# One stage for a decoder layer's output projection, routing and experts: shared weights split inside the projection, two shared steps placed between the last rows' turns and ranks

## The edit

One block holds both parts. `OutputStage` has the body of `project_out_and_route` with its `step` cut into named pieces, and `project_out_and_feed_forward` calls them. The shared expert's first weights are loaded after the fourth and fifth step of the output stage's DMA queue and split in its steps 5 to 7, the low parts on GpSimd instead of VectorE. The two steps without projection are taken apart: their turns, logits and ranks stand among the lifts of shared steps 0 and 1, and each queue ends them by shared step 3. The ranking of the experts' token lists starts at shared step 5 instead of 0, and 25 shared steps instead of 20 are ahead of the first expert, so 39 instead of 44 are placed among the experts. The stored rows go out before the normalised ones. SBUF and PSUM places are laid over one another to fit both.

```diff
@@ -1222,9 +1211,10 @@
                             sp.wait_ge(half0.att_stored[s], 16 * (B * HEADS // 4 // 2))
                     load_att(b + 1, u)
                 if 1 <= n <= HALVES:
+                    sp.wait_ge(added, tiles)
+                    sp.dma_start(x1_dram[b1, u1], x[u1][:]).then_inc(x1_stored[u1], 16)
                     sp.wait_ge(normed, tiles)
                     sp.dma_start(row_dram[b1, u1][:, :, 0:D], xrow[:, u1]).then_inc(row_stored[u1], 16)
-                    sp.dma_start(x1_dram[b1, u1], x[u1][:]).then_inc(x1_stored[u1], 16)
                     if n + 1 < HALVES:
 
...
+                nc.scalar.activation(sd[:], mv[:, :, 1], ACT.Sqrt, bias=eps[:, 0:1]).then_inc(rooted, 1)
+                act.wait_ge(offset_set, n + 1)
+                if b:
+                    act.wait_ge(row_stored[u], 16 * b)
+                for j in range(4):
+                    nc.scalar.activation(xrow[:, u, j], x[u][:, j], ACT.Identity, bias=offset[:, j:j + 1], scale=rs[:, j:j + 1]).then_inc(normed, 1)
+
+            def take_xt(n):
+                b, u = divmod(n, 2)
+                if b:
+                    act.wait_ge(xt_stored[u], 16 * b)
+                for k in range(KD):
+                    act.wait_ge(turned, 4 * n + k + 1)
+                    nc.scalar.copy(xt[:, u, k], pt[k % 2][:]).then_inc(xt_done, 1)
+
+            def exponentials(n):
+                act.wait_ge(nmax_done, n + 1)
+                for j in range(4):
+                    nc.scalar.activation(ex[:, j], lg[:, j], ACT.Exp, bias=nmax[:, j:j + 1], accum_out=tot[:, j:j + 1]).then_inc(exped, 1)
+
+            def take_logits(n):
+                act.wait_ge(gated, n + 1)
+                if n:
+                    act.wait_ge(lt_turned, n)
+                nc.scalar.copy(lt[0:EXPERTS], pg[0:EXPERTS, :]).then_inc(gate_out, 1)
+
+            def take_order(n):
+                b, u = divmod(n, 2)
+                act.wait_ge(order_turned, n + 1)
+                if b:
+                    act.wait_ge(ord_stored[u], 32 * b)
+                nc.scalar.copy(ordt[:, u], pk[:, 0:HALF // 2]).then_inc(ordt_done, 1)
+
+            def step(n):
+                b, u = divmod(n, 2)
+                if n >= 1:
+                    normalise(n - 1)
+                    take_xt(n - 1)
                 if n >= 2:
...
-                    if n != 1:
-                        pe.wait_ge(gate_out, n - 1)
-                    for k in range(KD):
-                        pe.wait_ge(xt_done, 4 * (n - 1) + k + 1)
-                        last = nc.tensor.matmul(pg[0:EXPERTS, :], gate[:, k], xt[:, u1, k], start=(k == 0), stop=(k == KD - 1))
-                    last.then_inc(gated, 1)
-                if here:
-                    project(u, n, 3, False)
+            def turn_rows(n):
+                u = n % 2
+                if n == 0:
+                    pe.wait_ge(consts, 48)
+                pe.wait_ge(normed, 4 * n + 4)
+                for k in range(KD):
+                    if n or k >= 2:
+                        pe.wait_ge(xt_done, 4 * n + k - 1)
+                    for j in range(4):
+                        last = nc.tensor.transpose(pt[k % 2][:, j * P:(j + 1) * P], xrow[:, u, j, k * P:(k + 1) * P], ident[:])
+                    last.then_inc(turned, 1)
+
+            def gate_logits(n):
+                if n:
+                    pe.wait_ge(gate_out, n)
+                for k in range(KD):
+                    pe.wait_ge(xt_done, 4 * n + k + 1)
+                    last = nc.tensor.matmul(pg[0:EXPERTS, :], gate[:, k], xt[:, n % 2, k], start=(k == 0), stop=(k == KD - 1))
+                last.then_inc(gated, 1)
+
+            def turn_order(n):
+                pe.wait_ge(order_done, 4 * n + 4)
+                if n:
+                    pe.wait_ge(ordt_done, n)
+                for j in range(2):
+
+                    last = nc.tensor.transpose(pk[:, j * P:(j + 1) * P], order[:, 2 * j:2 * j + 2].rearrange("p j e -> p (j e)"), ident[:])
+                last.then_inc(order_turned, 1)
+
+            def turn_logits(n):
+                if n:
+                    pe.wait_ge(nmax_done, n)
+                pe.wait_ge(gate_out, n + 1)
+                for j in range(4):
+                    last = nc.tensor.transpose(pl[:, j * P:(j + 1) * P], lt[:, j * P:(j + 1) * P], ident[:])
...
+def project_out_and_feed_forward(nc, t, wo, ahead, half0, regions):
 
     CHUNKS = ((0, P), (P, P), (2 * P, INTER - 2 * P))
     TILE_PARTS = 2
     SHARED_STEPS = TILES * TILE_PARTS
-    BEFORE = 20
+    RANK_FROM = 5
+    BEFORE = RANK_FROM + 20
     ROUNDS = CAPACITY // 8
     RING13, RING2 = 6, 4
...
-        raw2 = sb("f_raw2", [P, 2, 3, D])
-        w13 = [sb(f"f_w13_{part}", [P, RING13, 2 * INTER], F32R) for part in ("high", "low")]
-        w2 = [sb(f"f_w2_{part}", [P, RING2, D], F32R) for part in ("high", "low")]
-        scratch = sb("f_scratch", [P, N // 2])
+        up = [ctx.enter_context(nc.psum_tensor(f"f_up{n}", [P, 2, 512], F32)) for n in range(2)]
+        px, ph, py, pz = psum("f_px"), psum("f_ph"), psum("f_py"), psum("f_pz")
+        kept, stage, over_rows, over_x, over_first, over_att, over_wo = regions
+        sup = [kept(f"f_sup_{part}", [P, TILE_PARTS, KD, 2 * INTER], F32R) for part in ("high", "low")]
+        xraw = kept("f_xraw", [P, 2, KD, P])
+        raw13 = [over_rows("f_raw13_0", [P, KD, 2 * INTER]), over_x("f_raw13_1", [P, KD, 2 * INTER])]
+        best, lists = over_x("f_best", [P, CAPACITY]), over_x("f_lists", [P, P])
+        xs = [over_att(f"f_xs_{part}", [P, 2, KD, P], F32R) for part in ("high", "low")]
+        out = OutputStage(nc, ctx, t, wo, ahead, half0, stage, ([up[0][:, n] for n in range(2)], [up[1][:, n] for n in range(2)], pz, px, py))
+        ident = out.ident
+        products, rows_of, first_x = over_first
+        sdown = [products(f"f_sdown_{part}", [P, TILE_PARTS, 3, D], F32R) for part in ("high", "low")]
+        silu = products("f_silu", [P, 2, INTER])
+        h = products("f_h", [P, 2, 3 * P])
...
-        best = sb("f_best", [P, CAPACITY])
-        lists = sb("f_lists", [P, P])
...
+        SUP_OF_STEP = {5: range(0, 3), 6: range(3, 6), 7: range(6, 8)}
...
@@ -1563,13 +1587,27 @@
                 half, j = divmod(tile, 4)
                 sp.dma_start(xraw[:, tile % 2], t["xt2"].rearrange("b u p k s -> (b u) p k s")[half, :, :, j * P:(j + 1) * P]).then_inc(x_in[tile % 2], 16)
 
+            step, all_stored = out.sync(sp)
+            for n in range(4):
+                step(n)
+            load13(0, t["sw13"][0])
+            step(4)
+            load13(1, t["sw13"][1])
+            step(5)
+            sp.wait_ge(out.xt_stored[0], 16)
             load_x(0)
-            load13(0, t["sw13"][0])
             load_x(1)
-            load13(1, t["sw13"][1])
-            sp.dma_start(ident[:], t["ident"]).then_inc(consts, 16)
+            step(6)
+            step(7)
+
+            sp.wait_ge(out.projected, TILES)
             load2(0, t["sw2"][0])
             load2(1, t["sw2"][1])
+            step(8)
+            sp.wait_ge(xs_low, 1)
+            load_x(2)
+            step(9)
+            all_stored()
             for half in range(2):
                 sp.dma_start(order[half * EXPERTS:(half + 1) * EXPERTS],
                              t["order"][:, 2 * half:2 * half + 2].rearrange("e b u s -> e (b u s)")).then_inc(order_in, 16)
@@ -1582,9 +1620,6 @@
                 load2(r, t["w2"][r])
             for i in range(STEPS):
                 tile, after, before = tile_begun(i + 1), routed(i + 1), routed(i - 2)
-                if i == 0:
-                    sp.wait_ge(xs_low, 1)
-                    load_x(2)
                 if tile is not None and tile + 2 < TILES:
                     sp.wait_ge(xs_low, tile + 1)
                     load_x(tile + 2)
...
@@ -1624,31 +1661,40 @@
                 if ahead is not None:
                     gather(ahead)
                 if expert is not None:
-                    scatter((ROUTED, expert), y_done, row_at, y[:, expert % 2])
+                    scatter((ROUTED, expert), y_done, row_at, y[expert % 2][:])
                 if ended is not None:
                     scatter((TILE_PART, ended), z_done, token_at, z[:, ended % 2])
 
+            def low_sup(part, k):
+                pool.wait_ge(sup_high, KD * part + k + 1)
+                nc.gpsimd.tensor_tensor(sup[1][:, part, k], raw13[part][:, k], sup[0][:, part, k].bitcast(F32), ALU.subtract).then_inc(sup_low, 1)
+
+            def low_sdown(part, c):
+                pool.wait_ge(sdown_high, 3 * part + c + 1)
+                rows = chunk_rows(c)
+                nc.gpsimd.tensor_tensor(sdown[1][rows, part, c], raw2[rows, part, c], sdown[0][rows, part, c].bitcast(F32), ALU.subtract).then_inc(sdown_low, 1)
+
+            add_bias = out.gpsimd(pool)
+            for n in range(5):
+                add_bias(n)
+            for n in range(5, 8):
+                add_bias(n)
```

(206 more changed lines are left out.)

139 lines of the change are left out of this document (30 added, 109 removed).

## The computation

```python
x = x + (out @ Wo + bo)                       # out: attention, 16 heads x 32
xf = layernorm(x).reshape(4096, 512)
scores = softmax(xf @ gate_w.T)               # 64 experts
gate_vals, idx = top_k(scores, 6)             # at most 128 tokens per expert, in token order
h = silu(xe @ w1.T) * (xe @ w3.T)             # per expert, inner width 352
routed = sum of gate_val * (h @ w2.T) over a token's experts
z = (silu(xf @ sw1.T) * (xf @ sw3.T)) @ sw2.T # shared expert, inner width 704
x = x + routed + z
```

## Baseline

| | |
|---|---|
| median of 3 runs | 1933.72 us (1927.38 to 1935.34) |
| the profiled execution | 1920.4 us, span 1918.6 us |
| PE busy, x10057 | 1787.7 us (93%) |
| PE weight load (PEld) | 1378.5 us (72%) |
| DVE busy | 1325.8 us (69%) |
| ACT busy | 1027.8 us (54%) |
| POOL busy | 875.8 us (46%) |
| DMA moved | 339.68 MB, mean 177 GB/s |
| first output projection matmul | at 876.93 us |
| first matmul of the shared expert | at 1060.71 us |

### Profiler output for the unedited kernel

How to read it: one execution, slowest core, us unless ns; L and a number is a source line. 1 busy time by engine, 2 the same in 40 slices (tenths; PEclk the granted TensorE clock), 3 DMA queues, 4 the chain that set the end, 5 groups by cost and what they waited for, 6 DMA issues and landing times. The chain is left out here.

```text
span 1918.6 us, 28023 instructions
## 1 busy us (share of the span) xinstructions
PE 1787.7 (93%) x10057; PEld 1378.5 (72%) x10057; DVE 1325.8 (69%) x2329; ACT 1027.8 (54%) x1909; POOL 875.8 (46%) x810
## 2 busy tenths in 40 slices
PE   5899987999999999998994899999999999999997
PEld 4688864555555555545662799999999999989996
DVE  7699835556656566544896886777777778777774
ACT  5555543565555555653754323665565566555653
POOL 3378787666666666533230123333433334333332
PEclk9899997999999999999997899999999999999998
DMA  6155655344334433325875724879888989988984
GB/s 213 43 177 170 202 165 148 76 89 102 84 78 99 91 91 79 81 71 194 312 255 184 212 43 105 262 239 286 265 243 270 277 235 275 264 249 244 272 255 82
DMA packets 169866, 339.68 MB, mean 177 GB/s; under 512 B 22432, under 2 KB 75424, under 8 KB 160096
## 3 DMA queue, kind: packets, MB, share of 16 engines
q1 hardware_dynamic: 143424, 280.09, 46.0%
q0 software_dynamic: 25600, 57.70, 14.6%
q10 hardware_dynamic: 704, 0.10, 0.0%
HBM read 240.32 MB, written 95.19 MB: 175 GB/s over the span
## 5 line engine op out<-in xcount | busy, mean ns | idle before, releaser
L863 DVE TENSOR_REDUCE c_mx<-c_unit 128x2 f32<-128x832 f32 x256 | 253.1, 1020 | 209.9 <-PE c_unit L1025 209.1
L947 ACT ACTIVATE c_e<-c_ps 128x512 f32<-128x512 f32 x416 | 244.8, 602 | 237.5 <-PE c_ps L1039 210.6
L1651 DVE TENSOR_TENSOR f_w_low<-f_raw,f_w_high 128x704 fp32r<-128x704 f32 x256 | 225.4, 927 | 58.1 <-ACT f_w_high L1780 58.1
L832 POOL TENSOR_TENSOR c_es<-c_e 128x512 f32<-128x512 f32 x128 | 167.6, 1334 | 160.9 <-ACT c_e L947 160.9
L1618 POOL DMA_INDIRECT out<-f_y,f_row_at x64 | 114.5, 1789 | 267.6 <-DMA out<-f_y,f_row_at 123.7
L115 POOL DMA_INDIRECT ahead_rows<-kv_scratch,ahead_rowidx x208 | 198.4, 954 | 58.3 <-issue 55.6
L1780 ACT CAST f_w_high<-f_raw 128x704 fp32r<-128x704 f32 x256 | 185.4, 783 | 55.7 <-PE f_up L1856 55.6
L1800 ACT ACTIVATE f_silu<-f_up 128x352 f32<-128x352 f32 x128 | 59.4, 464 | 201.4 <-PE f_up L1856 201.4
L1856 PE MATMUL f_up<-f_sup_high,f_xs_high 128*128 128x352 f32 x512 | 129.3, 334 | 20.1 <-DVE f_sup_low L1641 15.4
L1656 DVE TENSOR_TENSOR f_w_low<-f_raw,f_w_high 128x512 fp32r<-128x512 f32 (+1 forms) x192 | 132.2, 707 | 21.8 <-ACT f_w_high L1788 21.6
L1618 POOL DMA_INDIRECT out<-f_z,f_token_at x32 | 52.7, 1646 | 184.0 <-DMA out<-f_y,f_row_at 129.3
(11 more groups left out here) (243 smaller groups left out, 4583.6 us busy)
## 6 DMA issues: line engine op xcount, KB each, us to landing
f_raw<-w SPq DMA_DIRECT2D x64, 1408.0 KB, 6.8
f_raw<-w SPq DMA_DIRECT2D x64, 512.0 KB
kv_scratch<-b_kvrow SPq DMA_DIRECT2D x32, 512.0 KB, 2.7
f_raw<-w SPq DMA_DIRECT2D x64, 192.0 KB
qh_scratch<-b_qh SPq DMA_DIRECT2D x32, 256.0 KB, 2.6
ql_scratch<-b_ql SPq DMA_DIRECT2D x32, 256.0 KB, 2.3
ahead_q<-qh_scratch SPq DMA_DIRECT2D x32, 256.0 KB, 4.2
c_q<-qh_scratch SPq DMA_DIRECT2D x32, 256.0 KB, 4.6
```

The costliest lines, as they stand in the source:

```text
L832: nc.gpsimd.tensor_tensor(es[:, u, j], e[:, u, j], e[:, u, 4 + j], ALU.add).then_inc(added, 1)
L863: nc.vector.tensor_reduce(mx[:, h, 2 * m:2 * m + 2, j], unit_of("scores", g, h, p)[:, :, 0:SLOTS], AX_X, ALU.max).then_inc(s1_read, 1)
L947: nc.scalar.activation(e[:, tt % 2, n], ps[at % 2][:], ACT.Exp, scale=SCALE).then_inc(exp_done, 1)
L1651: nc.vector.tensor_tensor(w13[1][:, at], raw13[:, r % 2, k], w13[0][:, at].bitcast(F32), ALU.subtract).then_inc(w13_low, 1)
```

## On the chip

The kernel needs nearly the same time, 0.49% more.

The changed kernel is slower. In runs alternating with the kernel before it takes 1940.08 us (median of 9) against 1929.28 us, a ratio of 1.0049 with a 95% interval of 1.0029 to 1.0069. The forecast was 17 us less, at 1917 us, between 1902 and 1931 us. Its profiled execution has a span of 1933.0 us, against 1918.6 us.

A forecast was written before the change was run, and what follows sets the result against it. The prediction took TensorE to set the pace from the first shared matmul to the end, after a 38 us stretch with little to do. Its sum was 1933.7 - 32 + 8 + 4 + 3 = 1917 us, between 1902 and 1931 us.

The forecast's parts named there:

- 32 us won: Between last projection and first shared matmul: loads and splits under the projection, shared steps in holes, take 32 us off.
- 8 us lost in the projection: In the projection: GpSimd takes low parts before the next rows' bias, VectorE has little slack to wait; 8 us back.
- 4 us for later loads: On DMA: 2.9 MB more, and first shared rows come behind late stores and weights; 4 us back.
- 3 us for the scatters: In the routed part: with fewer shared steps between experts, the chained scatters become tighter at times; 3 us back.
- The strongest way to the other side: Scatter chain sets the whole routed part, gives back some 18 us; with 16 us of projection stalls, kernel takes 1936 us.

## Review

### Why the prediction was wrong

Main cause. The change does shorten the path in front, by 11.8 us once the slower projection is taken off, and two things that it brings with it cost more than that: 7.7 and 14.7 us in the traces. The first is the chain of scatters among the experts. The move of five shared steps takes some 31.5 us of TensorE's work (6.3 us each) out of that part, but only two scatters, the links of the chain, since 12 instead of 10 shared tiles are finished ahead of it; at one link in 8.3 us (67 of them start in 545 us of the trace) that is 16.6 us. So up to 15 us come back, as an estimate from these rows, where the chain is what holds. It does: the kernel before with only this move made (25 instead of 20 shared steps ahead of the experts) took 1955.36 us against 1941.35 (ratio 1.0064, 12.4 us), with the changed kernel's stalls at the same steps. The second is a late load. The rows of shared tile 3 are asked for behind the last order stores, the order list and the first experts' weights, and TensorE stands still for 12.45 us; with that load moved forward alone, the ratio to the kernel before fell from 1.0049 to 0.9999. With the load moved and the shared tiles' scatters left out, the changed kernel took 1904.28 us against 1924.43 of the kernel before without those scatters. What the change is worth where neither holds it back is thus 20 us by the medians (11 to 29 by the intervals) and 14.8 us in the two traces, and 1.0049 is what is left of it with both.

The prediction summed 32 us won, 8 us lost in the projection, 4 us for later loads and 3 us for the scatters, and forecast 1917 us, between 1902 and 1931 us. Three of the four terms failed.

- 32 us off the path between the last projection and the first shared steps: 19.5 us were won. From the last row statistics to shared step 4 (to its silu on ScalarE, by which steps are compared here) the changed kernel takes 46.6 us instead of 66.1. The start came as forecast: the first lift stands 6.0 us behind the last projection matmul instead of 37.7. But the term counts only this start. The turns and logits, which the prediction named at 7 us of TensorE "now in between", aren't subtracted (6.0 us in the trace, 1047.64 to 1053.62), and the assumption that shared steps fill the holes of the last ranks failed: TensorE waited 7.45 us for the rows of shared step 2 and is busy only 16.1 of 28 us there. Their high part stood behind the down weights on ScalarE until 1061.15 us and their low part behind two sets of low parts on GpSimd until 1064.37 us. ScalarE, busy 22.5 of 28 us, has the normalisation, six table loads, the exponentials and the down weights in one queue.
- 8 us back in the projection: the size was right. It took 155.2 us instead of 147.5, and in other executions 153.2 and 157.2 us against 144.9 and 151.1 of kernels with the old projection. The mechanism, low parts in front of the bias on GpSimd, is not shown: with the bias put first the projection took 160.1 us and the kernel 1958.09 us. So the agreement is in part luck.
- 4 us for later loads: the place was named, with the late stores and weights, but no working was given, and the size was wrong. Between steps 4 and 6 the changed kernel lost 14.7 us, and moving the one load won 13.2 us of them in its trace and 9.7 us by the ratio. Asked for at 1087.73 us behind 4224 KB of weights, the 256 KB were there at 1103.44, with the silu of the step before held up behind them in ScalarE's queue; asked for ahead of the weights they landed after 2.9 us.
- 3 us for the chain of scatters: 7.7 us were lost from step 25 to step 126 in the trace, and by the runs 12.4 us in the kernel before with 25 shared steps first. The prediction saw that the links fill 33 us per five steps of TensorE, took that for balance "at times", and charged 3 us. But where the chain already fills the time, work taken away beside it wins only the links that go with it. The strongest way to the other side had this mechanism, at 18 us given back. Its 1936 us are near the measured time partly by luck: they also needed stalls of 16 us in the projection, where 7.7 us were lost.
- The sum: 19.5 us won less 7.7, less 14.7, less 7.7, with 1.5 us won between steps 6 and 25, leaves the changed kernel 9.1 us behind at step 126. The repeated runs say 9.5 us (0.49% of 1929.28). Of the 26 us between forecast and trace, 12.5 lie in the first term, 10.7 in the late load and 4.7 in the chain, less 0.3 in the projection and the 1.5.

The Trainium skill, page "DMA: Bandwidth & Descriptors", section "Rules for kernel authors", says that an accumulating DMA reads its destination and writes it later, so that another write to the same bytes in between is lost and each has to wait for the earlier one. No run here tries it without the wait; what the traces show is the price, a chain whose links take 4.7 to 11.1 us each among the experts of the kernel before, from issue to landing, one after another.

### What to carry to other kernels

Work that is moved ahead of a stage leaves that stage with less to hide its serial parts under. Where a chain of DMAs that wait for one another already takes as long as the compute beside it, count the moved work as a gain only as far as the chain gets shorter with it, however busy TensorE looks; whether the chain is at that point shows in how often its queue waits for the DMA ahead. And where a stage's start is pulled forward, list what each early step needs from the DMA queue in the order of need: one small load behind large ones cost here about half of the 19.5 us that the merge had won in front.

### What the runs showed of the hardware

GpSimd and VectorE hold each other up where both read SBUF, and a short operation pays most. Four VectorE gate operations of 128x64 took 5.15 us instead of 0.88 us while GpSimd added the bias to four tiles, and those additions took 7.12 us instead of 4.98 us, 2.14 us more, while VectorE's split of 2.27 us kept its time beside them. A gate operation took 1.29 us on average, about one bias addition (1.25 us). The gate operations have two inputs in SBUF; a reduction beside GpSimd's subtractions kept its 0.55 us. The Trainium skill, page "SBUF — State Buffer", section "Who interferes with whom", says that VectorE instructions with two SBUF inputs contend with GpSimd instructions that read SBUF, and that the pair of ports is locked for a whole instruction. The trace agrees, with the 1.29 us for a gate operation beside an addition of 1.25 us. So handing low parts from VectorE to GpSimd need not take their whole time off VectorE where the two meet.

Ahead of the change, in attention whose code is the same in all kernels, eight profiled executions put the first projection matmul at 876.93 to 898.97 us. A difference of spans between two traces under some 20 us says nothing here until that part is taken off.

A scatter of 128 rows of 512 took 4.7 to 11.1 us from issue to landing among the experts of the kernel before (median 7.0 us for an expert's, 8.2 us for a shared tile's), and leaving out 32 of 96 of them won 15.7 us in the kernel before, of which its single trace had shown one gap of 12.4 us against the usual 4.9 to 8.1.
